# A mixture-of-experts slot map by two-byte one-hot products, with the slot weights carried in the gathered rows

### What does this kernel compute?

```python
logits = xf @ router_w.T
probs = jax.nn.softmax(logits, axis=-1)
topw, topi = jax.lax.top_k(probs, K)                 # K = 2
topw = topw / (topw.sum(-1, keepdims=True) + 1e-06)
...
order = jnp.lexsort((-fw, fe))
se, sw, st = (fe[order], fw[order], ft[order])
...
keep = rank < capacity
pos = jnp.where(keep, rank, capacity)
disp = jnp.zeros((E, capacity + 1, D), x.dtype).at[se, pos].set(xf[st])
...
eo = jnp.einsum('ecf,efd->ecd', jax.nn.silu(g) * u, wd)
gathered = eo[se, jnp.minimum(pos, capacity - 1)]
contrib = gathered * (sw * keep.astype(x.dtype))[:, None]
out = jnp.zeros_like(xf).at[st].add(contrib)
```

### What was edited?

The products of the slot map take two-byte operands. In place of the token number it sums two numbers that fit two bytes, the token's place in its tile plus one and its tile, in the two column groups that held token number and weight; ScalarE makes one of the two. The spare rows come behind the placed ones instead of ahead. The weights no longer pass through the map: each token's weights for the eight experts are stored behind its normed row in DRAM (rows of 264 numbers instead of 256), the gather brings them along, and GpSimd copies the gathered column to `slot_weight`, one expert at a time.

```diff
+    ROW = D + E
+    x3n_dram = nc.dram_tensor("x3_normed_rows", [B * S, ROW], F32).ap()
...
-        at_row = [act_p[0][:, r * BATCH * P:(r + 1) * BATCH * P].rearrange("p (n m) -> p n m", n=BATCH) for r in range(RING_A)]
+        rows_at = [v[:, r * BATCH * P // 2:(r + 1) * BATCH * P // 2] for v in (arena[:, 20 * NT * E:], flat_tiles(bias_bc)) for r in two] + [attn[:, 7300:7300 + BATCH * P // 2]]
+        at_row = [v.bitcast(BF16).rearrange("p (n m) -> p n m", n=BATCH) for v in rows_at]
...
-        at_block = attn[:, 0:PLACED * 2 * BLOCKS].rearrange("p (n w b) -> p n w b", n=PLACED, w=2)
+        at_block = attn[:, 0:PLACED * BLOCKS].bitcast(BF16).rearrange("p (n w b) -> p n w b", n=PLACED, w=2)
...
+            dve.tensor_scalar(tile_b, token_f, token_f[:, 0:1], 1.0 / P, ALU.subtract, ALU.mult)
+            dve.tensor_scalar(next_p, token_f[:, 0:1], 1.0, None, ALU.add)
...
             def _(sp):
...
+                sp.wait_ge(found, KEPT)
+                    sp.dma_start(x3n_tiles[:, :, D:ROW], kept_w).then_inc(w_stored, 16)
...
             def _(act):
...
+                for c in range(2):
+                    act.wait_ge(place_ready, placed_at(c * NT // BATCH) - 1)
+                    act.activation(at_block[:, c * NT:(c + 1) * NT, 0, :], hot, ACT.Copy,
+                                   scale=next_p).then_inc(act_routed, 1)
...
             def _(pe):
...
+                for n in range(PLACED // BATCH):
+                    pe.wait_ge(place_ready, placed_at(n))
+                    if n % (NT // BATCH) == 0:
+                        pe.wait_ge(act_routed, 2 + n * BATCH // NT)
+                    for m in range(BATCH):
+                        last = pe.matmul(bank[7][:, 0:2 * BLOCKS], at_row[n % RING_A][:, m, :],
...
                 for k in range(SPARE_T):
-                    pe.wait_ge(place_ready, k + 1)
+                    pe.wait_ge(place_ready, placed_at(PLACED // BATCH - 1) + k + 1)
...
-                for n in range(PLACED // BATCH):
-                    pe.wait_ge(place_ready, SPARE_T + n + 1)
-                    for m in range(BATCH):
-                        last = pe.matmul(bank[7][:, 0:2 * BLOCKS], as_f32(at_row[n % RING_A][:, m, :]),
...
             def _(dve):
...
-                for k in range(SPARE_T):
-                    dve.tensor_tensor(spare_row[k], iota_row.unsqueeze(1).to_broadcast([P, E, P]),
-                                      spare_rank[:, k, :].unsqueeze(2).to_broadcast([P, E, P]), ALU.is_equal).then_inc(place_ready, 1)
-
+                dve.tensor_tensor(kept_w, weight_e, keep, ALU.mult).then_inc(found, 1)
...
-                    link(dve.tensor_tensor(hot, iota_row[:, 0:BLOCKS].unsqueeze(1).to_broadcast([P, NT, BLOCKS]),
-                                           block_of[:, mine].unsqueeze(2).to_broadcast([P, NT, BLOCKS]), ALU.is_equal))
-                    dve.tensor_tensor(at_block[:, mine, 0, :], hot,
-                                      token_1.unsqueeze(2).to_broadcast([P, NT, BLOCKS]), ALU.mult)
-                    link(dve.tensor_tensor(at_block[:, mine, 1, :], hot,
-                                           top_w[:, c, :].unsqueeze(2).to_broadcast([P, NT, BLOCKS]), ALU.mult))
+                    link(dve.tensor_tensor(hot, iota_b[:, 0:BLOCKS].unsqueeze(1).to_broadcast([P, NT, BLOCKS]),
+                                           block_b[:, mine].unsqueeze(2).to_broadcast([P, NT, BLOCKS]), ALU.is_equal))
+                    dve.tensor_tensor(at_block[:, mine, 1, :], hot,
+                                      tile_b.unsqueeze(2).to_broadcast([P, NT, BLOCKS]), ALU.mult).then_inc(place_ready, 1)
...
-                        dve.tensor_tensor(at_row[n % RING_A], iota_row.unsqueeze(1).to_broadcast([P, BATCH, P]),
-                                          place[:, n * BATCH:(n + 1) * BATCH].unsqueeze(2).to_broadcast([P, BATCH, P]),
+                        dve.tensor_tensor(at_row[n % RING_A], iota_b.unsqueeze(1).to_broadcast([P, BATCH, P]),
+                                          place_b[:, n * BATCH:(n + 1) * BATCH].unsqueeze(2).to_broadcast([P, BATCH, P]),
                                           ALU.is_equal).then_inc(place_ready, 1)
+                for k in range(SPARE_T):
+                    dve.tensor_tensor(spare_row[k], iota_row.unsqueeze(1).to_broadcast([P, E, P]),
+                                      spare_rank[:, k, :].unsqueeze(2).to_broadcast([P, E, P]), ALU.is_equal).then_inc(place_ready, 1)
...
-                dve.tensor_copy(slot_weight[:, :], bank[7][:, BLOCKS:2 * BLOCKS])
...
+                def take_weights(e):
+                    for t in range(ET):
+                        pool.wait_ge(x_in_e[t], 16 * (e + 1))
+                    pool.tensor_scalar(slot_weight[:, e * ET:(e + 1) * ET], x_e[:, :, D + e], 0.0, None,
+                                       ALU.add).then_inc(w_taken, 1)
+                    pool.wait_ge(w_taken, e + 1)
...
                     pool.wait_ge(turned_e, e + 2)
+                    take_weights(e + 1)
                     if e + 2 < E:
                         gather(e + 2)
...
+                pool.wait_ge(w_stored, 16)
                 gather(0)
                 cut_down(0)
                 pool.wait_ge(turned_e, 1)
+                take_weights(0)
                 gather(1)
...
+                    act.wait_ge(w_taken, e + 1)
...
+                    dve.wait_ge(w_taken, e + 1)
```

More of the change, by code:

```diff
@@ L76, in build @@
     fac2_dram = nc.dram_tensor("cond_rows", [2, B, D], F32).ap()
-    x3n_dram = nc.dram_tensor("x3_normed_rows", [B * S, D], F32).ap()
+    ROW = D + E
+    x3n_dram = nc.dram_tensor("x3_normed_rows", [B * S, ROW], F32).ap()
     CUTS = 2 * HP + NF
@@ L750, in build @@
         shifted_lg = sem("shifted_lg")
[L751 to L754, removed]
+        act_routed = sem("act_routed")
+        found = sem("found")
         iota_set = sem("iota_set")
@@ L758, in build @@
         inverted = sem("inverted")
+        w_stored = sem("w_stored")
         slots_ready = sem("slots_ready")
@@ L786, in build @@
         iota_row = xg2[:, 768:768 + P]
-        place, block_of = (xg2[:, 896 + 64 * i:960 + 64 * i] for i in two)
+        weight_e, kept_w = (attn[:, 6560 + 256 * i:6816 + 256 * i].rearrange("p (t e) -> p t e", t=NT) for i in two)
+        place, block_of = (attn[:, 6420 + 64 * i:6484 + 64 * i] for i in two)
         by_c = lambda v: v.rearrange("p (c t) -> p c t", c=2)
@@ L795, in build, with placed_at @@
         RING_A = 5
-        at_row = [act_p[0][:, r * BATCH * P:(r + 1) * BATCH * P].rearrange("p (n m) -> p n m", n=BATCH) for r in range(RING_A)]
-        spare_row = [attn[:, NT * 2 * BLOCKS + k * E * P // 2:NT * 2 * BLOCKS + (k + 1) * E * P // 2].bitcast(BF16).rearrange(
+        def placed_at(n):
+            return n + 1 + n // (NT // BATCH) + 1
+        rows_at = [v[:, r * BATCH * P // 2:(r + 1) * BATCH * P // 2] for v in (arena[:, 20 * NT * E:], flat_tiles(bias_bc)) for r in two] + [attn[:, 7300:7300 + BATCH * P // 2]]
+        at_row = [v.bitcast(BF16).rearrange("p (n m) -> p n m", n=BATCH) for v in rows_at]
+        spare_row = [attn[:, 3200 + k * E * P // 2:3200 + (k + 1) * E * P // 2].bitcast(BF16).rearrange(
             "p (e m) -> p e m", e=E) for k in range(SPARE_T)]
         spare_part = xg2[:, 616:616 + SPARE_T].bitcast(BF16).rearrange("p (k w) -> p k w", w=2)
-        at_block = attn[:, 0:PLACED * 2 * BLOCKS].rearrange("p (n w b) -> p n w b", n=PLACED, w=2)
-        hot = attn[:, 5632:5632 + NT * BLOCKS].rearrange("p (n b) -> p n b", n=NT)
+        at_block = attn[:, 0:PLACED * BLOCKS].bitcast(BF16).rearrange("p (n w b) -> p n w b", n=PLACED, w=2)
+        iota_b = xg2[:, 1024 - P // 2:1024].bitcast(BF16)
+        block_b, place_b = (attn[:, 6300 + 32 * i:6332 + 32 * i].bitcast(BF16) for i in two)
+        tile_b = attn[:, 6400:6416].bitcast(BF16)
+        next_p = attn[:, 6416:6417]
+        empty = attn[:, 7220:7220 + BLOCKS]
+        hot = attn[:, 2560:2560 + NT * BLOCKS // 2].bitcast(BF16).rearrange("p (n b) -> p n b", n=NT)
         by_slot = attn[:, 7168:7168 + BLOCKS]
@@ L809, in build @@
         consts_set = sem("consts_set")
-        wm_ready = sem("wm_ready")
-        wm_turned_ready = sem("wm_turned_ready")
+        turned_r = sem("turned_r")
         part_q_ready = sem("part_q_ready")
         counted_q = sem("counted_q")
-        thr_found = sem("thr_found")
-        thr_turned = sem("thr_turned")
         def in_order(v):
@@ L832, in build @@
         COUNTS = len(LEAPS) + 1 + QUARTERINGS + 1
+        WEIGHED, THRESHOLDS, PARTS = 1, 2, 3
+        KEPT = PARTS + 5
         def routing_iotas(pool):
@@ L841, in routing_constants @@
             dve.tensor_copy(iota_row, iota_i)
+            dve.tensor_copy(iota_b, iota_i)
             dve.tensor_copy(token_f[:, :], token_i[:, :])
@@ L888, in store_x3n @@
                     sp.wait_ge(x3_normed, g + 1)
-                    sp.dma_start(x3n_tiles[:, GT * g:GT * (g + 1), :], ctx_nat[:, :, :]).then_inc(x3n_stored, 16)
```

(89 more changed lines are left out.)

### What does the profiler show before the change?

How to read it: one execution, slowest core, us unless ns; L and a number is a source line. 1 busy time by engine, 2 the same in 40 slices (tenths; PEclk the granted TensorE clock), 3 DMA queues, 4 the chain that set the end, 5 groups by cost and what they waited for, 6 DMA issues and landing times. The chain is left out here.

```text
span 2535.0 us, 50871 instructions
## 1 busy us (share of the span) xinstructions
PE 2385.3 (94%) x19638; PEld 2132.9 (84%) x19638; DVE 1785.4 (70%) x4774; ACT 1501.3 (59%) x4485; POOL 512.1 (20%) x467
## 2 busy tenths in 40 slices
PE   8879999999999999999999999999999925899997
PEld 6668888889888988888898889888988825899997
DVE  6578787777777777777777777777777676455552
ACT  3456666676667666766766676667667500444442
POOL 5420111012001201120120012001100000556653
PEclk9879999999999999999999999999999955899999
DMA  8833244225322532343243225323432410233331
GB/s 279 288 102 101 84 146 147 84 84 168 124 84 92 171 113 84 125 139 110 88 158 126 84 92 175 109 86 107 151 102 92 139 45 24 107 96 110 99 78 21
DMA packets 124844, 292.50 MB, mean 115 GB/s; under 512 B 11238, under 2 KB 65722, under 8 KB 124602
## 3 DMA queue, kind: packets, MB, share of 16 engines
q1 hardware_dynamic: 116924, 278.76, 33.7%
q0 software_dynamic: 7680, 10.49, 2.3%
HBM read 262.96 MB, written 26.25 MB: 114 GB/s over the span
## 5 line engine op out<-in xcount | busy, mean ns | idle before, releaser
L1065 ACT ACTIVATE arena<-bank,nmx 128x256 f32<-128x256 f32 x1024 | 481.8, 487 | 31.0 <-DVE nmx L1518 27.9
L1071 ACT ACTIVATE arena<-bank 128x512 f32<-128x512 f32 x464 | 255.0, 596 | 282.1 <-PE bank L1298 280.5
L1268 PE MATMUL bank<-parts 128*128 128x256 f32 x3072 | 410.7, 284 | 2.5 <-DVE parts L1513 2.5
L1268 PEld LDWEIGHTS bank<-parts 128*128 128x128 f32 x3072 | 386.3, 192 | 3.9 <-DVE parts L1513 2.9
L1518 DVE TENSOR_REDUCE nmx<-bank 128x2 f32<-128x512 f32 x512 | 330.1, 679 | 28.6 <-PE bank L1289 27.0
L1527 DVE TENSOR_SCALAR arena<-arena,rrec 128x256 f32<-128x256 f32 x1024 | 324.5, 359 | 18.0
L1306 PE MATMUL bank<-arena 128*64 128x256 f32 x2048 | 277.5, 392 | 8.5 <-ACT arena L1076 4.7
L924 POOL TENSOR_SCALAR veps<-aggr 128x2 f32<-128x2 f32 (+1 forms) x56 | 13.5, 241 | 1342.3 <-DVE aggr L1484 1120.0
L1298 PE MATMUL bank<-ident,arena 128*128 128x128 f32 x2048 | 279.4, 279 | 1.6 <-DVE arena L1527 1.6
L1289 PEld LDWEIGHTS bank<-parts 64*128 64x128 f32 x3072 | 197.3, 185 | 92.0 <-issue 85.2
L1523 DVE RECIPROCAL rrec<-rsum 128x2 f32<-128x2 f32 x512 | 84.7, 165 | 250.6 <-ACT arena L1065 249.7
(11 more groups left out here) (284 smaller groups left out, 3675.8 us busy)
## 6 DMA issues: line engine op xcount, KB each, us to landing
parts<-cut_tiles SPq DMA_DIRECT2D x384, 512.0 KB, 3.4
cut_tiles<-parts SPq DMA_DIRECT2D x24, 512.0 KB, 6.4
attn<-in_L_ffn_wd_dram SPq DMA_DIRECT2D x8, 1024.0 KB, 5.6
attn<-in_L_ffn_wg_dram SPq DMA_DIRECT2D x7, 1024.0 KB, 4.9
attn<-in_L_ffn_wu_dram SPq DMA_DIRECT2D x7, 1024.0 KB, 8.7
xg<-in_x_dram SPq DMA_DIRECT2D x12, 512.0 KB, 6.4
ctx_nat<-in_ctx_dram SPq DMA_DIRECT2D x12, 512.0 KB, 4.6
out_dram<-z SPq DMA_DIRECT2D x8, 512.0 KB, 4.9
```

What stands on the lines that cost most here:

```text
L1065: last = act.activation(probs[N % 2][u][:, t, :], bank[u][:, t * S:(t + 1) * S], ACT.Exp, bias=nmx[:, u, t:t + 1], accum_out=rsum[:, u, t: ...
L1071: act.activation(pT[u][:, :, :], bank[2 + u][:, :].rearrange("p (k q) -> p k q", k=BT), ACT.Copy).then_inc(pT_saved, 1)
L1268: last = pe.matmul(b[:, w * S:(w + 1) * S], tile[i][:, w, k, :], src[j][:, k, cols], start=(k == 0 and n == 0), stop=(k == DK - 1 and n == 2))
```

### How long did it take before?

| | |
|---|---|
| Median of 3 runs | 2538.49 us (2538.08 to 2539.07) |
| The profiled execution: time, span | 2536.75 us, 2535.0 us |
| Mean granted TensorE clock | 0.961 of full speed |
| TensorE busy | 2385.3 us (94%) |
| VectorE busy | 1785.4 us (70%) |
| ScalarE busy | 1501.3 us (59%) |
| GpSimd busy | 512.1 us (20%) |

### What was predicted before the run?

It took one chain through VectorE and TensorE at the slot map as the bound; VectorE's terms from 2102.77 us ended near 2131.5 instead of 2148.6 us, 17 us less, giving 2521.5 us, range 2514 to 2528.

### Did it help?

Change in run time: -0.66%.

The changed kernel takes 2522.39 us, the median of four runs (2518.60 to 2523.75), against 2538.43 us before (2538.08 to 2539.07): 16.0 us less, a ratio of 0.9934 with a 95% interval from 0.9917 to 0.9951. Its profiled execution took 2521.47 us, with a span of 2519.7 us instead of 2535.0.

What follows compares the result with a forecast made beforehand.

Steps and rivals of the forecast that it cites:

- TensorE follows VectorE: At the slot map: eight two-byte products take under 1.1 us, less than VectorE's 1.16 us per batch; the 15.08 us wait goes.
- No gain for VectorE from narrow types: VectorE's one-hots at the slot map: two-byte results are no faster per element than f32, so no gain expected.
- The sum, term by term: VectorE's slot-map steps added from 2102.77 us: end near 2131.5 instead of 2148.6 us, 17 us less.
- Kept weights: First term at the slot map, the weights of kept tokens: 0.4 us.
- places and blocks: Second term of VectorE's work at the slot map: 4.8 us.
- two rounds: Third term at the slot map: two times 1.5 + 1.5 + 4.6 us, one product each given to ScalarE, 15.1 us.
- last products and small steps: Final term at the slot map, the last products and six small steps: 1.5 us.
- Spare rows last: Spare rows' one-hots come at the end of the slot map's chain and cost 6.9 us there.
- The store of weights: New DRAM store of 4,096 32-byte pieces: at most 23.2 us, ending before the gather, issued some 28 us later.
- the way in which the prediction would have failed: Small pieces cost far more, the weights' store lands 50 us after issue, first gather waits: 2544 us; slower had chance 0.04.
- the gather and the experts stay: Behind the slot map: unchanged, as 3% longer rows and one small GpSimd operation per expert lie beside TensorE's work.

### Why was the prediction right?

Measured were 2522.39 us against 2521.5 predicted, 16.0 us less than before instead of 17. That the two lie 0.9 us apart is partly luck, as the changed kernel's runs lie 5.2 us apart. Main cause: the slot map's 64 products on TensorE went from f32 to two-byte operands, which cut a batch of eight from 3.45 to 0.71 us, so that VectorE no longer waits 15.08 us for them. Put back to f32 alone, the changed kernel takes 2533.68 us, 11.3 us more; with the products alone made two-byte, the kernel before takes 2523.63 us, and the stretch from logits to slot numbers is shorter by 14.13 of the change's 17.16 us.

- **TensorE follows VectorE.** The prediction estimated under 1.1 us for eight two-byte products, less than the 1.16 us that VectorE needs to make their operands. They take 0.71 us at a granted clock of 0.50. In f32 the same eight took 3.45 us (27.59 us for 64): the trace has two matmuls of 215 ns for each f32 product and one of 89 ns for each two-byte product. The prediction calls the 128 matmuls products and doesn't name the halving of their number; its estimate for eight was drawn from the spare rows' products, which were two-byte already. TensorE turned from the engine that ends the stretch into one that waits 0.42 us for VectorE before half of its batches.
- **No gain for VectorE from narrow types.** It holds: the one-hots over 40 blocks take 1.49 us in bf16 as in f32, two batches of place one-hots 2.35 us where four took 4.62 to 4.63 us in f32. The Trainium skill, "VectorE: DVE Perf Modes", section "What auto-detection actually checks", says that the faster two-operand mode wants every tensor 16-bit with a step of one; these one-hots broadcast an operand along the inner dimension, so by that rule they stay at the plain rate, and the trace agrees (1.49 and 1.49 us).
- **The sum, term by term.** The prediction added up VectorE's steps from the kept weights to the slot numbers. Kept weights 0.34 us (0.4 predicted), places and blocks 4.82 (4.8), two rounds 14.95 (15.1, though its rounded terms add up to 15.2), spare rows 6.89 (6.9), last products and small steps 1.63 up to the end of the last one (1.5): 28.63 us in all, 28.7 predicted. The stretch that was summed ends at 2132.20 us, 16.4 us sooner than before, as it begins 0.8 us later; the stretch from logits to slot numbers is 17.16 us shorter.
- **Spare rows last.** The prediction put the spare rows' one-hots at the end of VectorE's chain, and that was right. Putting them first again moves the slot numbers by 0.3 us, so the order is no part of the gain as the change stands. With the products back to f32 the stretch is still 6.08 us shorter than before, and by the rows most of that is the order; no run shows it apart from ScalarE's product.
- **The store of weights.** The prediction bounded its 4,096 pieces by 23.2 us, eight times a store of 512 pieces; it landed in 4.5 us, a fifth of that bound, and the way in which the prediction would have failed, a first gather waiting for it, didn't come near: the gather began 29 us after the store's issue. GpSimd's copy of the weights takes 0.23 to 0.25 us per expert; it stands ahead of the next expert's gather, and what follows the first expert's 192 products takes 340.44 us with it as without.
- **The step that missed: "the gather and the experts stay".** The gather did, to the hundredth (16.34 us from slot numbers to the first product). The first expert's 192 products took 30.92 instead of 29.82 us, because the granted clock rose from 0.50 to 1.00 about 5.6 instead of 3.2 us behind its first product. Whether f32 or two-byte products stand ahead doesn't decide that: with f32 products back, 27.57 us of them ahead, the rise came 5.7 us behind the first product and the 192 products took 30.97 us; with the products alone made two-byte in the kernel before, 3.7 and 30.06 us. What sets the moment of the rise stays open. Another 0.76 us was lost ahead of the routing. Both lie within the scatter of runs of the kernel before, 7.5 us in 14; that they are the change's doing isn't shown.

### What carries over to other kernels?

When one engine makes small operands and another consumes them, compare what a batch costs on each: narrowing the operands pays only on the engine that ends last, and only down to the other's rate (here from 3.45 to 0.71 us of TensorE for a batch of eight against 1.16 us of VectorE). After that, moving work off the new bound (3.03 us here, by giving two products to ScalarE) is what counts, and the order of the batches stops mattering. To judge a change of some microseconds in a kernel whose runs scatter by as many, measure from a mark before it to a mark behind it in the trace: the stretch from logits to slot numbers took 94.07 us in the changed kernel and 94.06 us with idle TensorE filled, while the changed kernel's four runs lie 5.2 us apart.

### What did the hardware show beyond that?

- A store of 4,096 pieces of 32 bytes landed in 4.5 us, where 512 pieces of 1 KB took 3.0 us in the same execution: eight times the pieces and a quarter of the bytes cost 1.5 us more.
- For each f32 product of the map (128 x 128 by 128 x 80) the trace has two matmuls, 0.43 us together, and for a two-byte one a single matmul of 0.09 us, both at a granted clock of 0.50.
- TensorE's granted clock stayed at 0.50, the lower of its two levels (1.2 of 2.4 GHz), through 27.59 us of f32 products of 80 columns, with TensorE busy all that time, in the kernel before. It rose to 1.00 in that kernel 3.2 us into the first expert's products of 320 columns. With idle TensorE filled by products of 512 columns it rose 4.8 us after a row of 18 of them began, and fell back to 0.50 behind 4 us in which TensorE was busy for 1.32 us. The Trainium skill, "TensorE: Matmul & The Clock Gate", section "What's actually happening", says that the default state is throttled and that activity releases the throttle: the trace agrees for the products of 320 and 512 columns and differs for the f32 products of 80 columns, behind which, after 27.59 us without a gap, the clock was still 0.50; here the measurement decides.
